# Layer-norm scale and shift on GpSimd with a power, in place of Newton chains on VectorE

**Profiler page.** How to read it: one execution, slowest core, us unless ns; L and a number is a source line. 1 busy time by engine, 2 the same in 40 slices (tenths; PEclk the granted TensorE clock), 3 DMA queues, 4 the chain that set the end, 5 groups by cost and what they waited for, 6 DMA issues and landing times.

```text
span 674.0 us, 15448 instructions
## 1 busy us (share of the span) xinstructions
PE 600.2 (89%) x5212; PEld 406.8 (60%) x5212; DVE 417.2 (62%) x928; ACT 346.7 (51%) x572; POOL 394.7 (59%) x333
## 2 busy tenths in 40 slices
PE   3698679999998999998879999999999999999990
PEld 1243235565565655554545778787878787878860
DVE  5998775897676854899964444444544544444540
ACT  3988387697678874654454333333333333333330
POOL 6589589888763122431372546666757665657542
PEclk9899865797659999999999999999999999999995
DMA  8443501143226889875556545666665666655532
GB/s 269 87 77 78 143 1 34 32 111 66 33 33 167 198 178 257 279 137 122 130 134 97 112 79 98 96 107 89 105 91 104 97 102 91 109 89 96 100 36 33
DMA packets 121102, 72.44 MB, mean 107 GB/s; under 512 B 91779, under 2 KB 114246, under 8 KB 121030
## 3 DMA queue, kind: packets, MB, share of 16 engines
q1 hardware_dynamic: 101974, 44.01, 29.0%
q0 software_dynamic: 19056, 27.43, 24.5%
HBM read 29.47 MB, written 22.15 MB: 77 GB/s over the span
## 4 chain that ended last, share of the span: by engine, by line
PE 47%; DVE 13%; POOL 12%; issue 8%; SPq 7%; ACT 7%; DMA 4%; POOLq 0%; ACTq 0%; DVEq 0%
PE bank L1544 46%; POOL arena L730 5%; SPq L550 5%; DMA out<-w_stage,map_i 3%; DVE hidden L1434 2%; DVE bank L1442 2%; POOL arena L723 2%; POOL arena L639 2%; PE bank L1910 1%; ACT arena L825 1%; POOL arena L653 1%; POOL qx L646 1%; DVE arena L1406 1%; DVE bank L1130 1%; ACT arena L927 1%
## 5 line engine op out<-in xcount | busy, mean ns | idle before, releaser
L1544 PE MATMUL bank<-arena 128*128 128x34 f16 (+6 forms) x1282 | 135.4, 249 | 30.2 <-DMA arena<-in_bk 7.4
L1544 PE MATMUL bank<-qx,arena 128*128 128x256 f16 (+1 forms) x1584 | 157.8, 289 | 2.3 <-DVE arena L1095 1.0
L754 POOL DMA_INDIRECT out<-w_stage,map_i x71 | 114.2, 1609 | 72.3 <-DMA out<-w_stage,map_i 33.6
L1544 PEld LDWEIGHTS bank<-qx,arena 128*128 (+1 forms) x1584 | 126.2, 101 | 23.9 <-issue 8.1
L1544 PEld LDWEIGHTS bank<-arena 128*128 128x128 f16 (+2 forms) x1282 | 72.7, 106 | 82.4 <-issue 39.7
L1513 DVE TENSOR_TENSOR hidden<-bank,hidden 128x512 f32<-128x512 f32 x71 | 49.1, 691 | 107.8 <-ACT hidden L1027 107.8
L741 POOL DMA_INDIRECT qx<-rows_d,map_i x71 | 75.1, 1057 | 55.9 <-DVE lane_w L1505 30.6
L1027 ACT ACTIVATE hidden<-bank 128x512 f32<-128x512 f32 x71 | 42.5, 598 | 125.6 <-PE bank L1544 125.6
L1544 PE MATMUL bank<-arena,w_stage 128*128 x852 | 104.8, 273 | 1.5 <-ACT w_stage L1033 1.2
L1544 PEld LDWEIGHTS bank<-arena,w_stage 128*128 128x128 f16 x852 | 82.0, 98 | 18.7 <-issue 4.9
L1544 PE MATMUL bank<-qx,w_sh 128*128 128x512 f16 x384 | 89.2, 379 | 4.5 <-DVE hidden L1434 2.7
(11 more groups left out here) (194 smaller groups left out, 701.3 us busy)
## 6 DMA issues: line engine op xcount, KB each, us to landing
w_stage<-in_w_all SPq DMA_DIRECT2D x27, 512.0 KB, 3.9
out<-x_sb POOLq DMA_DIRECT2D x16, 512.0 KB, 6.9
x_sb<-in_x SPq DMA_DIRECT2D x8, 512.0 KB, 6.8
rows_d<-arena SPq DMA_DIRECT2D x8, 512.0 KB, 4.0
qx<-rows_d,map_i POOLq DMA_INDIRECT x71, 3.2
qx<-qx SPq DMA_TRANSPOSE x71, 4.0
out<-w_stage,map_i POOLq DMA_INDIRECT x71, 4.0
arena<-arena SPq DMA_TRANSPOSE x56, 2.5
```

The costliest lines, as they stand in the source:

```text
L754: pool.indirect_dma_start(out=out, out_offset=bass.IndirectOffsetOnAxis(ap=map_i[:, 1, i:i + 1], axis=0), in_=y_sb[:, r], in_offset=None, ...
L1544: return pe.matmul(o, a, b, start=first, stop=last, skip_group_check=not check)
```

**Old kernel.**

| | before |
|---|---|
| median of the runs | 671.09 us |
| span of the profiled execution | 674.0 us |
| TensorE busy | 600.2 us (89%) |
| VectorE busy | 417.2 us (62%), 928 instructions |
| ScalarE busy | 346.7 us (51%), 572 instructions |
| GpSimd busy | 394.7 us (59%), 333 instructions |
| chain that ended last | PE 47%, DVE 13%, POOL 12%, ACT 7% |

**Computes.**

```python
def _layernorm(x, axis=-1, eps=1e-05):
    m = jnp.mean(x, axis=axis, keepdims=True)
    v = jnp.var(x, axis=axis, keepdims=True)
    return (x - m) / jnp.sqrt(v + eps)
...
x = x + xattn(_layernorm(x), ctx_768, ...)     # 16 heads, 64 keys for each batch
x = x + ffn(_layernorm(x), ...)                # shared + top 2 of 8 experts
```

**Patch.** GpSimd makes 1/sqrt(variance + eps) as an elementwise power with -0.5, and the shift as -mean times that; VectorE keeps the moments alone, and counts each finished variance in a semaphore. The Newton rounds on VectorE are gone. Six calls are put into GpSimd's order of work: four of the first norm (4, 4, 8 and 16 tiles, as before) between its constants and low parts, one of the second norm at the head of unit 15, and one behind the first two stores of x.

```diff
-            def scale_and_shift(t, ins):
-                link(ins)
-                y = bank[6][:, t]
-                rsqrt_guess(dve, link, mv2[:, t, 1], ve2[:, t], bits2[:, t], y)
-                for out_y in (y, y, rstd2[:, t]):
-                    rsqrt_round(dve, link, ve2[:, t], t2[:, t], y, out_y)
-                dve.scalar_tensor_tensor(out=shift2[:, t], in0=mv2[:, t, 0], scalar=-1.0, in1=rstd2[:, t],
-                                         op0=ALU.mult, op1=ALU.mult).then_inc(moments_ready, 1)
-            scale_and_shift(slice(0, GT), moments1(0))
...
         @block.gpsimd
         def _(pool):
+            pool_links = [0]
+            def rstd_and_shift(t, done):
+                pool.tensor_scalar(ve2[:, t], mv2[:, t, 1], EPS, None, ALU.add).then_inc(pool_link, 1)
+                pool.tensor_scalar(t2[:, t], mv2[:, t, 0], -1.0, None, ALU.mult).then_inc(pool_link, 1)
+                pool_links[0] += 2
+                pool.wait_ge(pool_link, pool_links[0])
+                pool.tensor_tensor(rstd2[:, t], ve2[:, t], minus_half[:, t], ALU.pow).then_inc(pool_link, 1)
+                pool_links[0] += 1
+                pool.wait_ge(pool_link, pool_links[0])
+                pool.tensor_tensor(shift2[:, t], t2[:, t], rstd2[:, t], ALU.mult).then_inc(done, 1)
+            def scale_and_shift(t):
+                pool.wait_ge(half_ready, 1)
+                pool.wait_ge(variance_ready, t.stop)
+                rstd_and_shift(t, moments_ready)
+            def scale_and_shift2(t):
+                pool.wait_ge(variance2_ready, t.stop)
+                rstd_and_shift(t, rstd_ready)
+            pool.memset(minus_half, -0.5).then_inc(half_ready, 1)
...
             pool.affine_select(out=head_mask, ...)
+            scale_and_shift(slice(0, GT))
             pool.wait_ge(const_ready, 22)
...
             pool.wait_ge(const_ready, N_CONST)
+            scale_and_shift(slice(GT, 2 * GT))
             normal_low(0)
             pool.wait_ge(wq_hi, 1)
             pool.tensor_tensor(wq_hl[:, 1], wq_f, wq_hl[:, 0], ALU.subtract).then_inc(wq_lo, 1)
+            scale_and_shift(slice(2 * GT, 4 * GT))
             normal_low(1)
             keys(0, 0)
             normal_low(2)
+            scale_and_shift(slice(4 * GT, NT))
             for n in range(NG):
                 query_low(n)
...
             def unit(u):
+                if u == NU - 1:
+                    scale_and_shift2(slice(0, LN2_FIRST * GT))
...
             for g in range(2):
                 store_x(g)
+            scale_and_shift2(slice(LN2_FIRST * GT, NT))
...
         @block.vector
             def unit(u):
-                if u == NU - 1:
-                    scale_guess2(slice(0, LN2_FIRST * GT))
-                    scale_and_shift2(slice(0, LN2_FIRST * GT))
...
-                if k == 2:
-                    scale_guess2(slice(LN2_FIRST * GT, NT))
-                if k == 3:
-                    scale_and_shift2(slice(LN2_FIRST * GT, NT))
```

More of the change, by code:

```diff
@@ L13 @@
 P = 128
-RSQRT_LINKS = 12
-MAGIC = 1597463007.0
 def build(nc, x, ctx_t, wq, bq, wk, bk, wv, bv, wo, bo, gate_t, w_all, out):
@@ L172, in build @@
         ve2 = carve([NT], F32)
-        bits2 = carve([NT], I32)
+        minus_half = carve([NT], F32)
         t2 = carve([NT], F32)
@@ L273, in build @@
         klo_ready = sem("klo_ready")
+        half_ready = sem("half_ready")
+        pool_link = sem("pool_link")
+        variance_ready = sem("variance_ready")
+        variance2_ready = sem("variance2_ready")
         moments_ready = sem("moments_ready")
@@ L472, in known @@
             return 0 <= u - lag < NU
[L474 to L484, removed]
         @block.sync
@@ L1060, in moments1 @@
                 for i in range(GT):
-                    ins = dve.bn_aggr(mv2[:, GT * g + i], stats1[:, GT * g + i])
-                return ins
-            def scale_and_shift(t, ins):
-                link(ins)
-                y = bank[6][:, t]
-                rsqrt_guess(dve, link, mv2[:, t, 1], ve2[:, t], bits2[:, t], y)
-                for out_y in (y, y, rstd2[:, t]):
-                    rsqrt_round(dve, link, ve2[:, t], t2[:, t], y, out_y)
-                dve.scalar_tensor_tensor(out=shift2[:, t], in0=mv2[:, t, 0], scalar=-1.0, in1=rstd2[:, t],
-                                         op0=ALU.mult, op1=ALU.mult).then_inc(moments_ready, 1)
-            scale_and_shift(slice(0, GT), moments1(0))
[L1075 to L1078, removed]
+                    dve.bn_aggr(mv2[:, GT * g + i], stats1[:, GT * g + i]).then_inc(variance_ready, 1)
+            for g in range(4):
+                moments1(g)
             dve.wait_ge(k_copied, HF)
@@ L1081, in _ @@
             for g in range(4, NG):
-                ins = moments1(g)
-            scale_and_shift(slice(4 * GT, NT), ins)
+                moments1(g)
             dve.wait_ge(const_ready, N_CONST)
@@ L1156, in normalise @@
                 ins.then_inc(of_ready, 1)
[L1158 to L1164, removed]
             def residual(v):
@@ L1176, in moments @@
                 for t in range(UT):
-                    link2(dve.bn_stats(stats[:, v % 2, t], x_sb[:, UT * v + t, :]), False)
+                    dve.bn_stats(stats[:, v % 2, t], x_sb[:, UT * v + t, :]).then_inc(ln2_link, 1)
             def mean_and_variance(v):
-                dve.wait_ge(ln2_link, seen2[0])
+                dve.wait_ge(ln2_link, UT * (v + 1))
                 for t in range(UT):
-                    link2(dve.bn_aggr(mv2[:, UT * v + t], stats[:, v % 2, t]), False)
+                    dve.bn_aggr(mv2[:, UT * v + t], stats[:, v % 2, t]).then_inc(variance2_ready, 1)
             def split_lo(q):
@@ L1227, in rows_of @@
                 mean_and_variance(v)
[L1229 to L1246, removed]
             def low_half(g):
```

**Predicted.** The prediction took the path that sets the end to include ScalarE's first scaling, waiting for VectorE's chain; only this place counted. The sum was 671.1 - 1.6 = 669.5 us, range 667.6 to 672.0 us.

**Effect.** Slower: a run takes 1.6% more time than it did.

The changed kernel takes 682.37 us (median of 6 runs, 676.34 to 684.57) beside 671.32 us for the kernel before in the same sessions (667.4 to 673.8): a ratio of 1.0156, 95% interval 1.0119 to 1.0193. It is slower by about 10.5 us (0.0156 x 671). The ratios in this document are formed from fast runs alone and need not equal the quotient of two medians.

A forecast was written before the change was run, and what follows sets the result against it.

The forecast's parts named there:

- One price for every power: GpSimd's chain at the head: 0.5 to 0.7 us for the power, about 1 us for each of three more short chains.
- a power of 3 us or more: Strongest way to lose: first scaling about 1 us later, some 3 us in GpSimd's order, about 673 us; slower had chance 0.14.
- GpSimd has 3.42 us idle to take the new one: Unit 15 of the attention: GpSimd's idle time of 3.42 us was to take the new chain, at no counted cost.
- The second norm brings nothing: Second norm, in unit 15 and the shared expert behind it: no gain and no loss counted.
- The gain at the head: ScalarE's first scaling waits 2.76 us for VectorE's chain; GpSimd's takes 1.0 to 1.2 us, a gain of about 1.6 us.
- From there the gain travels on: Behind the head: constants done in time, later chains fit GpSimd's 1.87 us idle ahead of the low part, nothing counted.
- VectorE's freed time: Unit 15, where the clip still waits 0.24 us for TensorE, and the nearly gapless shared expert: worth nothing.

**Why the prediction was wrong.**

The forecast was 669.5 us, a gain of 1.6 us; the kernel takes 682.37 us beside 671.32, ratio 1.0156 (1.0119 to 1.0193). The main cause is the power of GpSimd in unit 15 of the attention: 3.57 us for 20 columns, right ahead of that unit's low parts, the remainders in half precision that TensorE waits for. With that one operation made a multiply of 0.22 us, and nothing else touched, a ratio of 1.0105 (1.0073 to 1.0137) fell to 1.0024 (1.0005 to 1.0043), about 5.4 us (by the medians 4.0); both of these kernels have the third store of x ahead of the last chain.

**One price for every power.** The forecast took 0.5 to 0.7 us for the power, which no row showed, and about 1 us for each later chain. Measured, a power takes 1.04 us for 4 columns and about 0.16 us more for each further one, 3.57 us for 20. This is the term that was mis-sized, and two others hang on it. The forecast named a power of 3 us or more as the way to lose, but priced it at 673 us, as a delay in the first norm alone. With a multiply in place of all six powers the kernel took 673.99 us beside 672.04, ratio 1.0032 (0.9993 to 1.0072): about four fifths of the loss are the power's price and what follows from it. The Trainium skill (GPSIMD Engine Reference, 4.1 Engine selection) sends elementwise adds, multiplies and maxima to VectorE and puts GpSimd at about half its speed for two-input operations. The trace agrees in the direction: the plain multiply of 4 columns took 0.20 us there and 0.16 us on VectorE; the power took 1.04.

**"GpSimd has 3.42 us idle to take the new one."** This step, for the chain in unit 15, failed. The chain in unit 15 takes 4.6 us (193.66 to 198.2), more than the idle time. And the idle time read was one execution's: it ended when the clip, the exp and the cast came through, and in the changed execution they came earlier: ScalarE's cast started at 193.17 us in place of 196.30, which puts the low parts' input at an estimated 193.9 us, when GpSimd had barely ended unit 14's (193.57). The low parts started 6.5 us after the clips in place of 3.2, TensorE was busy 4.10 of 8 us, and then its granted clock was 0.50 for 8 us, and twelve products that took 2.75 us together took 3.94. From the clips of unit 15 to the second step of the shared expert it took 26.7 us in place of 20.4. This stretch is 26.7 us in the other kernel that has the power in unit 15, and 19.9 to 20.4 us in all six that don't, the one before among them. The half clock after a stall is what the Trainium skill (TensorE: Matmul & The Clock Gate, Part 1) describes, an array clock of 1.2 or 2.4 GHz that falls when the engine idles; this trace agrees with 0.50 right behind the stall.

**"The second norm brings nothing."** This step failed as well. The forecast spoke of unit 15 and of VectorE's freed time, and never of the second norm's other chain (tiles 20 to 31) or of what stands behind it in GpSimd's order. There it waits for the last variances, and the third store of x, which used to go out at about 215 us, went out at 229.3 us, on top of the transposes of group 3 (8.25 us in the queue in place of 6.04). Later TensorE waited 4.66 us for a transpose of group 6, and its clock fell once more. From the second to the fourteenth step of the shared expert it took 59.2 us in place of 53.2; in the three kernels with the late store it is 58.5 to 59.2 us, in the five with the early one 52.2 to 56.3. With the store put ahead alone the kernel took 678.05 us beside 672.04, ratio 1.0105 (1.0073 to 1.0137). This second cause is likely and not shown: one pair of kernels differs by the store alone, with one trace of each, and the intervals of their times meet. Nor is it the only thing that decides the wait: one kernel with the early store waited 3.38 us all the same. What slows a transpose stays open.

**The gain at the head.** The chain of group 0 was to be done sooner on GpSimd, so that ScalarE's first scaling starts earlier. The place was right and the size wrong: the chain took 1.97 us (9.27 to 11.24) and not 1.0 to 1.2, and ScalarE started at 11.28 us in place of 11.76, a gain of 0.48 us and not 1.6.

**"From there the gain travels on."** It didn't. GpSimd's constants were done before the first rounded group, as forecast (14.19 us beside 14.42), but the second chain stood between them and the first low part, so that this started at 16.28 us in place of 15.06, and no time was counted for the later chains; the third and fourth chain took 2.6 and 3.9 us. The last low part of the first norm started 1.4 us late. With the first norm alone changed the kernel took 673.29 us beside 672.04, ratio 1.0035 (1.0001 to 1.0069). With the multiply the first low part starts at 14.0 us, 1.0 us early: the mechanism was there, at a price that the power doesn't have.

**VectorE's freed time.** The forecast gave it no worth, in unit 15 because the clips still waited 0.24 us for TensorE behind VectorE's chain. That reading was of one execution, with TensorE at a granted clock of 0.50 from 186 to 194 us. With that chain back on VectorE and the third store ahead, the clock was 0.92 there, the clips started as the chain ended, and TensorE waited 2.73 us for them in place of 0.42. From the start of unit 14's clips to that of unit 15's it takes 8.2 to 8.3 us in the four kernels that have the chain on VectorE, and 5.9 to 7.5 us in the four that don't. So the freed time was worth something just ahead of the stretch that the power then lengthened. How much of a kernel's time that is was not tried apart; no kernel with freed VectorE time was faster than the one before.

**What to carry to other kernels.**

Price an operation for each size in which it is used, not once: here the first chain had 4 columns and the dear one 20. Work that moves to an engine with idle time still moves into that engine's order; look at what stands right behind it and when that would run if everything ahead came early, since idle time in a profile, and a short wait too, is what was left in one execution, at its clock. A wait put into a queue's order holds up all that follows, the stores too. The Trainium skill (Perfetto Trace Analysis, Optimizing GPSIMD Operations) says to "Prefer implementations on other engines where possible"; here 15 small VectorE steps (2.9 us, from 188.15 to 191.05 us before the change) were cheaper than four of GpSimd's with the power among them (4.6 us), and with a multiply in its place these take 1.2 us.

**What the runs showed of the hardware.**

- The elementwise power on GpSimd costs by columns: 1.04, 1.67, 2.31, 2.94 and 3.57 us for 4, 8, 12, 16 and 20 columns of 128 partitions, where the plain multiply took 0.20 us for 4 and 0.23 us for 20.
- A stall of a few microseconds costs more than itself: TensorE was busy 0.93 us from 200 to 204 us, the granted clock was 0.50 from 204 to 212 us, and twelve products that take 2.75 us together before the change took 3.94.
- Four transposes of a group take 5.14 to 11.33 us in their queue. In the three kernels in which groups 3 and 6 were long (7.25 to 8.25 and 7.28 to 8.71 us) TensorE waited 4.66 to 4.95 us; in three in which group 7 was (10.14 to 11.33 us) it waited 0.41 to 1.43.
